# Two of four expert pairs take their second product from fp16 halves, and the first pair of sequences has its x transposed on TensorE

## The chip, the cores and the metric

One core of one Trainium2 chip. The metric is the device time of one execution in microseconds (us); the kernel before takes 165.37 us, the median of 3 runs (165.12 to 165.46).

## What is computed

Eight sequences of 512 tokens with 128 features go through one layer. x is layer-normalised to xn; the output is the sum of x, a gated linear attention of xn, and a mixture of experts of xn.

```python
xn = _layernorm(x, axis=-1)
x = x + attn(xn, w_qkv, w_swiglu, w_out) + ffn(xn, w_router, wi, wo)

# attn
q, k, v = split(einsum('btd,ed->bte', rms_norm(xn), w_qkv), 3)
w = exp(rms_norm(k)); kv = w * v
y = sigmoid(rms_norm(q)) * cumsum(kv, 1) / (cumsum(w, 1) + 1e-06)
u, g = split(einsum('bte,fe->btf', y, w_swiglu), 2)
attn = xn + einsum('btd,ed->bte', u * silu(g), w_out)

# ffn: 8 groups (one per sequence), 8 experts, 2 chosen per token, 64 slots each
dispatch, combine = routing(xn, w_router)
expert_in = einsum('gth,gtec->gech', xn, dispatch)
h = gelu(einsum('gech,ehf->gecf', expert_in, wi))
expert_out = einsum('gecf,efh->gech', h, wo)
ffn = einsum('gech,gtec->gth', expert_out, combine)
```

## The kernel before, in words

The eight sequences are worked on as four pairs (PAIRS, n = 0 to 3), each of G = 2 sequences of J = 4 tiles of 128 tokens. Every engine has its own hand-written list of steps, and the engines meet only through semaphores. A list is first_round, then middle_round for a = 1, 2, 3 with b = a - 1, then last_round. A middle round finishes pair b (attention scans, experts, output) while it starts pair a (load, normalise, projections, routing). "Round 1" below is middle_round(1). The order of each list, and the PSUM bank (of 8) that each step writes (the table at L150 to L159), are written out by hand; a step that takes over a bank waits for the step that read it last.

The steps that the text speaks of, by engine:

- **SyncE (SP), L225 to L296**, issues the DMAs in order: loads of x (L232), of w_qkv and the router (L235, L236), of wi (L243), of the small weights (L239, L240), of wo (L246); transpose_x (L252), a DMA transpose of the fp16 halves of xn of one sequence into xnT; transpose_D (L259); stores (L264).
- **TensorE, L299 to L662.** Where fp32 accuracy is wanted from fp16, an operand is held as a high half and a low half, and three of the four products of halves are summed (HALVES, L314). So do project (L380, q, k, v), route (L341, router logits), swiglu (L446), expert_up (L512, first expert product, 12 matmuls per expert). dispatch (L467) gathers tokens into expert slots, gates (L480) gathers their probabilities. expert_down (L537), the second expert product, is in fp32: for a pair ep of experts, 2 sequences, 4 blocks of F and 2 experts, 16 matmuls with 64 columns of weights (the hidden values) each; expert a of the pair writes PSUM partitions a*64 to a*64+63. attention_out (L552, fp32) and combine (L561) build the output. turn_w, turn_kv, turn_eq (L401, L413, L423) transpose tiles; keep_clock (L325) issues matmuls of a constant in the first round only, to keep TensorE busy.
- **ScalarE, L665 to L853.** round_wi (L692) rounds wi to its high half; copy_qkv (L704 to L707) reads a projection from PSUM, with the squares' sums; it waits for rms_xn. exp_qk (L722), log_den and inverse_den (L732, L744; 1/den by logarithm and exponential), tanh_gate (L749), copy_ein (L754), gelu (L764). The exponentials and gelu/tanh lie in different tables, loaded by L669 and L673.
- **VectorE, L856 to L1211.** statistics, mean_var, normalise_x (L907, writes xn); rest_w_in, rest_w_gate, rest_wi (low halves of weights); sum_w and sum_kv (L996, L1005, scans along tokens); denominator, den_by_inverse, first_mix, mix, y_high, y_low (L1052); gate_v, gate_u; copy_logits (L917), choose (L919 to L939), count, slots, place (L983, the dispatch matrix D), softmax; copy_gates, eo_high, eo_low (L1085, L1092, halves of the weighted expert output); finish (L1101).
- **GpSimd (POOL), L1214 to L1368.** variance, deviation (powers -1/2), high_x and low_x (L1280, L1285, fp16 halves of xn), rms_of_xn (L1274), counts_before (L1322 to L1336), mean_squares and rms (L1299, L1305), halves_p, weigh_v (L1311), add_x (L1293, the residual).

In the kernel before, x of a pair goes through high_x, low_x, transpose_x (DMA), and then project and route.

## Time and profile before

| | us |
|---|---|
| median of 3 runs (lowest, highest) | 165.37 (165.12, 165.46) |
| the profiled execution, its own time | 164.92 |
| its span, first to last instruction | 163.2 |
| TensorE busy (PE) | 147.1, 90% |
| VectorE busy (DVE) | 131.0, 80% |
| ScalarE busy (ACT) | 121.4, 74% |
| GpSimd busy (POOL) | 80.3, 49% |
| mean granted TensorE clock | 0.969 of full speed |

The profile is of one execution. A digit of the page's strips is the tenths of one of 40 equal slices; in the line of the granted clock it is tenths of full speed. Busy shares are averages over the span; matmuls are pipelined, so a busy PE is not PE at its peak. PEld is TensorE's weight load, which runs beside PE. The chain that ended last is followed back from the last instruction: at each step to what released it, or to the instruction before it on its engine. It is 61% PE, 10% POOL, 10% issue (time for which the profile shows no wait), 8% DVE, 6% DMA.

### The profile page before, as it was taken

What the parts mean: (1) busy time and instruction counts of PE and PEld (TensorE: products, weight loads), DVE (VectorE), ACT (ScalarE), POOL (GpSimd) and SP (SyncE); (2) the same over time, 40 slices, a digit from 0 to 9 for tenths busy, and PEclk for the clock granted to TensorE, in tenths of its full rate; (3) what the DMA queues carried; (4) which work ended last, traced back from release to release, by engine and by line L of the source; (5) the groups of instructions that cost most, each with busy time, mean ns of one, the idle gap of its engine ahead of it and who ended that gap; (6) DMA issues with size and microseconds to landing.
All of it is one profiled execution on the core that took longest, in us unless ns stands there. A gap on an engine that the chain in (4) does not pass through costs nothing.

```text
span 163.2 us, 4964 instructions
## 1 busy us (share of the span) xinstructions
PE 147.1 (90%) x1774; PEld 110.7 (68%) x1774; DVE 131.0 (80%) x332; ACT 121.4 (74%) x363; POOL 80.3 (49%) x126
## 2 busy tenths in 40 slices
PE   3394984899998999999999999999999999999991
PEld 0122431489885687798865897997847968988790
DVE  1788739499999995989998986999989956999531
ACT  3208987999937999899539999897389999893200
POOL 5388059970792269804860869118905695000000
PEclk9999567799999999999999999999999999999999
DMA  4986892912033004970060019910520079000004
GB/s 146 269 324 129 231 286 41 215 56 84 0 63 70 0 8 105 216 197 4 0 129 4 0 47 189 252 39 0 82 50 2 4 170 218 6 4 0 4 0 129
DMA packets 36472, 15.39 MB, mean 94 GB/s; under 512 B 25440, under 2 KB 34400, under 8 KB 36448
## 3 DMA queue, kind: packets, MB, share of 16 engines
q1 hardware_dynamic: 36448, 15.08, 38.6%
q8 instruction: 14, 0.23, 0.6%
q14 instruction: 10, 0.08, 0.2%
HBM read 6.69 MB, written 2.10 MB: 54 GB/s over the span
## 4 chain that ended last, share of the span: by engine, by line
PE 61%; POOL 10%; issue 10%; DVE 8%; DMA 6%; ACT 2%; SPq 1%; POOLq 0%; DVEq 0%; ACTq 0%
PE bank L537 14%; PE bank L512 10%; PE bank L561 7%; PE bank L380 6%; DMA wi_sb<-in_L_ffn_wi_dram 6%; PE bank L467 5%; PE bank L446 5%; POOL rqk L1305 4%; PE bank L552 4%; PE bank L401 2%; PE bank L341 2%; PE bank L413 2%; PE bank L423 2%; DVE wi_lo L883 2%; POOL kv L1311 2%
## 5 line engine op out<-in xcount | busy, mean ns | idle before, releaser
L537 PE MATMUL bank<-wo_sb,hid 128*64 128x128 f32 x512 | 31.5, 276 | 0.0
L537 PEld LDWEIGHTS bank<-wo_sb,hid 128*64 128x64 f32 x512 | 27.6, 137 | 2.6 <-issue 1.4
L764 ACT ACTIVATE hid<-bank 128x512 f32<-128x512 f32 x32 | 18.8, 597 | 10.7 <-PE bank L512 9.9
L512 PE MATMUL bank<-ein_hi,wi_hi 128*128 128x128 f16 x128 | 22.9, 220 | 0.1
L380 PE MATMUL bank<-w_in,xnT 128*128 128x384 f16 x96 | 21.1, 357 | 1.9 <-issue 1.6
L512 PE MATMUL bank<-ein_lo,wi_hi 128*128 128x128 f16 x128 | 22.8, 219 | 0.0
L512 PE MATMUL bank<-ein_hi,wi_lo 128*128 128x128 f16 x128 | 22.8, 219 | 0.0
L704 ACT ACTIVATE sq<-bank 128x128 f32<-128x128 f32 x64 | 18.6, 326 | 4.3 <-PE bank L380 4.3
L722 ACT ACTIVATE eqw<-qkv,rqk 128x128 f32<-128x128 f32 x64 | 19.4, 413 | 1.1 <-POOL rqk L1305 1.1
L467 PE MATMUL bank<-D,xh 128*128 128x512 f16 x64 | 17.2, 408 | 2.1 <-DVE D L983 2.1
L1305 POOL TENSOR_TENSOR rqk<-msq,minus_half 128x8 f32<-128x8 f32 x8 | 15.5, 1939 | 0.6
L704 ACT ACTIVATION_READ_ACCUMULATOR sq<-bank 128x1 f32 x64 | 15.7, 257 | 0.0
L380 PEld LDWEIGHTS bank<-w_in,xnT 128*128 128x128 f16 x96 | 9.3, 105 | 9.3 <-issue 4.5
L996 DVE TENSOR_TENSOR_SCAN wsum<-ones,bank 128x512 f32<-128x512 f32 x8 | 9.7, 1210 | 6.7 <-PE bank L401 6.7
L561 PE MATMUL bank<-eo_hi,DT 128*128 128x128 f16 x128 | 14.7, 219 | 0.0
L561 PE MATMUL bank<-eo_lo,DT 128*128 128x128 f16 x128 | 14.7, 219 | 0.0
L512 PEld LDWEIGHTS bank<-ein_hi,wi_hi 128*128 128x128 f16 x128 | 12.5, 98 | 2.7 <-issue 1.9
L907 DVE TENSOR_SCALAR xn<-xs,mv,rstd 128x128 f32<-128x128 f32 x32 | 13.2, 486 | 1.2 <-POOL rstd L1252 1.1
L706 ACT ACTIVATE qkv<-bank 128x256 f32<-128x256 f32 x32 | 14.2, 443 | 0.0
L707 ACT ACTIVATE qkv<-bank,rms_xn 128x128 f32<-128x128 f32 x32 | 14.0, 437 | 0.0
L512 PEld LDWEIGHTS bank<-ein_hi,wi_lo 128*128 128x128 f16 x128 | 12.5, 98 | 0.6
L561 PEld LDWEIGHTS bank<-eo_hi,DT 128*128 128x128 f16 x128 | 12.5, 98 | 0.2
(112 smaller groups left out, 352.6 us busy)
## 6 DMA issues: line engine op xcount, KB each, us to landing
xs<-in_L_attn_x_dram SPq DMA_DIRECT2D x8, 256.0 KB, 3.3
wi_sb<-in_L_ffn_wi_dram SPq DMA_DIRECT2D x1, 2048.0 KB, 9.3
out_dram<-out_sb SPq DMA_DIRECT2D x8, 256.0 KB, 2.9
wq_rows<-in_L_attn_w_qkv_dram SPq DMA_DIRECT2D x1, 192.0 KB, 3.9
ws_rows<-in_L_attn_w_swiglu_dram SPq DMA_DIRECT2D x1, 128.0 KB, 8.5
xnT<-xh SPq DMA_TRANSPOSE x8, 3.1
wo_rows<-in_L_attn_w_out_dram SPq DMA_DIRECT2D x1, 64.0 KB, 8.6
DT<-D SPq DMA_TRANSPOSE x4, 7.1
```

The costliest lines, as they stand in the source:

```text
L380: mm = pe.matmul(bank[PROJ_B[g][j]][:, 0:QKV], xnT[g][:, x_half, j * P:(j + 1) * P], w_in[:, w_half], start=(i == 0), stop=(i == 2))
L467: mm = pe.matmul(bank[EIN_B[g][m]][:], xh[:, g, m, j, :], D[:, g * J + j].rearrange("p e c -> p (e c)"), start=(j == 0), stop=(j == J - 1))
L512: mm = pe.matmul(bank[HID_B[e]][:, f], (wi_hi, wi_lo)[w_half][:, e, f], (ein_hi, ein_lo)[in_half][:, e].rearrange("p g c -> p (g c)"), sta ...
L537: mm = pe.matmul(bank[EO_B[ep]][a * C:(a + 1) * C, g * H:(g + 1) * H], hid[(2 * ep + a) % 4][:, k, g, :], wo_sb[:, 2 * ep + a, k, :], star ...
L561: mm = pe.matmul(bank[ACC_B[g]][:, j * P:(j + 1) * P], DT[:, g * J + j, ep, :], half[:, ep, g, :], start=False, stop=(ep == EP - 1 and i = ...
L704: nc.scalar.activation(sq[g][:, j, i], b[:, i * H:(i + 1) * H], ACT.Square, scale=float(H) ** -0.5, accum_out=ssq[g][:, j, i:i + 1])
L706: nc.scalar.activation(qkv[g][:, j, 0:2 * H], b[:, 0:2 * H], ACT.Copy)
L707: nc.scalar.activation(qkv[g][:, j, 2 * H:], b[:, 2 * H:QKV], ACT.Copy, scale=rms_xn[:, t:t + 1]).then_inc(qkv_read[g], 1)
L722: i = nc.scalar.activation(eqw[g][:, j, m], qkv[g][:, j, m * H:(m + 1) * H], ACT.Exp, scale=rqk[g][:, j, m:m + 1])
L764: nc.scalar.activation(hid[e % 4][:].rearrange("p k g c -> p (k g c)"), bank[HID_B[e]][:], ACT.Gelu_apprx_tanh).then_inc(hid_ready, 1)
L907: i = nc.vector.tensor_scalar(xn[:, t], xs[:, t], mv[:, t, 0:1], rstd[:, t:t + 1], ALU.subtract, ALU.mult)
L1305: nc.gpsimd.tensor_tensor(rqk[g][:].rearrange("p j n -> p (j n)"), msq[g][:].rearrange("p j n -> p (j n)"), minus_half[:], ALU.pow).then_i ...
```

## The change

Five things change together.

1. expert_down of the pairs ep = 1 and 3 (experts 2, 3, 6, 7) becomes expert_down16 for n = 1, 2, 3: hid and wo are held as fp16 halves, and three products of halves are summed. The halves of hid come from GpSimd (hid_high) and VectorE (hid_low); those of wo from ScalarE (round_wo) and VectorE (rest_wo) during round 1, into the room of wi_sb, whose contents are no longer needed then. ep = 0 and 2, and all of n = 0, stay in fp32.
2. For n = 0, x is transposed by TensorE from xn (first_transpose, 8 fp32 transposes), and ScalarE and VectorE make the halves from PSUM. The DMA transposes of n = 0 go; GpSimd's halves of x stay, for dispatch.
3. Half of round_wi (experts 1, 3, 5, 7) goes from ScalarE to GpSimd.
4. The orders of all five lists, the table of banks and the waits that follow from it are new. Round 1 has a list of its own; keep_clock is called 14 times with 2 matmuls each instead of 6 times with 16 in all.
5. res becomes a ring of two pairs, sq becomes fp16.

The core of the diff; what is left out is the rest of the new waits, which follow from the table of banks, and the lists of the last round:

```diff
+        wi_room = wi_sb[:].rearrange("p e f -> p (e f)").bitcast(F16).rearrange("p (n e k h) -> p n e k h", n=2, e=E, k=KF)
+        wo_hi, wo_lo = wi_room[:, 0], wi_room[:, 1]
...
-        res = sb("res", [P, PAIRS, GJ, H])
+        res = sb("res", [P, 2, GJ, H])
...
-        sq = [sb(f"sq{g}", [P, J, 2, H]) for g in range(G)]
+        sq = [sb(f"sq{g}", [P, J, 2, H], F16) for g in range(G)]
...
-        WARM_B, WARM_N = (7, 5, 4, 6, 5, 2), (3, 3, 3, 3, 2, 2)
+        WARM_B, WARM_N = (4, 7, 7, 2, 4, 7, 3, 4, 2, 6, 4, 7, 1, 6), (2, 2, 2, 2, 2, 2, 2, 2, 2, 2, 2, 2, 2, 2)
...
             def first_round():
+                load_x(0, 0)
                 load_x(0, 1)
-                load_x(0, 0)
                 load_w_in()
                 load_wi()
                 load_w_gate()
-                transpose_x(0, 0)
-                transpose_x(0, 1)
                 load_wo()
                 transpose_D(0)
...
+            def first_transpose(g):
+                pe.wait_ge(ident_ready, 1)
+                pe.wait_ge(xn_ready[g], 1)
+                for j in range(J):
+                    mm = pe.transpose(bank[XP_B[g]][:, j * P:(j + 1) * P], xn[:, g * J + j], ident[:])
+                mm.then_inc(xp_done[g], 1)
...
+            def expert_down16(n, ep):
+                pe.wait_ge(hid_lo_ready[DOWN16.index(2 * ep)], n)
+                pe.wait_ge(hid_lo_ready[DOWN16.index(2 * ep + 1)], n)
+                if n == 1:
+                    pe.wait_ge(wo_lo_ready, 4)
...
+                for g in range(G):
+                    for k in range(KF):
+                        for i, (h_half, w_half) in enumerate(HALVES):
+                            for a in range(2):
+                                e = 2 * ep + a
+                                mm = pe.matmul(bank[EO_B[ep]][a * C:(a + 1) * C, g * H:(g + 1) * H],
+                                               (hid_hi, hid_lo)[h_half][ring(n, e)][:, k, g, :],
+                                               (wo_hi, wo_lo)[w_half][:, DOWN16.index(e), k, :],
+                                               start=(g == 0 and k == 0 and i == 0), stop=(k == KF - 1 and i == 2),
+                                               skip_group_check=True)
+                mm.then_inc(eo_done, 1)
...
             def middle_round(a):
                 b = a - 1
                 dispatch(b, 1, 0)
-                dispatch(b, 0, 0)
                 turn_w(b, 0)
                 turn_eq(b, 0)
                 dispatch(b, 1, 1)
                 turn_kv(b, 0)
+                turn_eq(b, 1)
+                dispatch(b, 0, 0)
                 turn_w(b, 1)
                 dispatch(b, 0, 1)
-                gates(b)
-                turn_eq(b, 1)
                 expert_up(b, 0)
-                turn_kv(b, 1)
                 expert_up(b, 1)
                 expert_up(b, 2)
                 expert_up(b, 3)
+                gates(b)
                 expert_down(b, 0)
+                turn_kv(b, 1)
                 expert_up(b, 4)
-                expert_down(b, 1)
                 expert_up(b, 5)
+                expert_up(b, 6)
                 swiglu(b, 0)
-                expert_up(b, 6)
+                expert_down16(b, 1)
                 expert_down(b, 2)
                 expert_up(b, 7)
...
+            def first_high_xT(g):
+                act.wait_ge(xp_done[g], 1)
+                nc.scalar.activation(xnT[g][:, 0], bank[XP_B[g]][:], ACT.Copy).then_inc(xTh_ready[g], 1)
+
+            def round_wo(e):
+                act.wait_ge(wo_in, 16)
+                act.wait_ge(wi_lo_ready, E)
+                nc.scalar.activation(wo_hi[:, DOWN16.index(e)], wo_sb[:, e], ACT.Copy).then_inc(wo_hi_ready, 1)
...
             def middle_round(a):
                 b = a - 1
                 copy_ein(b, 1, 0)
+                log_den(b, 0)
+                inverse_den(b, 0)
                 copy_ein(b, 0, 0)
                 copy_ein(b, 1, 1)
-                log_den(b, 0)
                 copy_ein(b, 0, 1)
-                inverse_den(b, 0)
                 load_gelu_tanh()
...
+            def first_low_xT(g):
+                dve.wait_ge(xTh_ready[g], 1)
+                nc.vector.tensor_tensor(xnT[g][:, 1], bank[XP_B[g]][:], xnT[g][:, 0], ALU.subtract).then_inc(xT_first[g], 1)
+
+            def rest_wo(e):
+                dve.wait_ge(wo_hi_ready, RWO.index(e) + 1)
+                nc.vector.tensor_tensor(wo_lo[:, DOWN16.index(e)], wo_sb[:, e], wo_hi[:, DOWN16.index(e)],
+                                        ALU.subtract).then_inc(wo_lo_ready, 1)
+
+            def hid_low(n, e):
+                dve.wait_ge(hid_hi_ready[DOWN16.index(e)], n)
+                nc.vector.tensor_tensor(hid_lo[ring(n, e)][:], hid[e % 4][:], hid_hi[ring(n, e)][:],
+                                        ALU.subtract).then_inc(hid_lo_ready[DOWN16.index(e)], 1)
...
+            def hid_high(n, e):
+                pool.wait_ge(hid_ready, nth(n, E, e))
...
+                nc.gpsimd.tensor_scalar(hid_hi[ring(n, e)][:], hid[e % 4][:], 0.0, 1.0, ALU.add, ALU.mult).then_inc(hid_hi_ready[DOWN16.index(e)], 1)
+
+            def round_wi(e):
+                pool.wait_ge(wi_in, 16)
+                nc.gpsimd.tensor_scalar(wi_hi[:, e], wi_sb[:, e], 0.0, 1.0, ALU.add, ALU.mult).then_inc(wi_hi_by_pool, 1)
...
+                if n > 1:
+                    pool.wait_ge(out_ready[0], n - 1)
+                    pool.wait_ge(out_ready[1], n - 1)
+                nc.gpsimd.tensor_tensor(res[:, n % 2], xs[:], xn[:], ALU.add).then_inc(res_ready, 1)
```

The new lists where they bear on the steps of the prediction, in words. TensorE, first round: five keep_clock, turn_w_in, three keep_clock, both first_transpose, keep_clock, project(0,1,0), route(0), project(0,0,0), project(0,0,1), keep_clock, project(0,1,1), two keep_clock, turn_w_gate, the other projections with positions(0) before the last, two keep_clock. ScalarE, first round: copy_w_in, both first_high_xT, round_wi(0), copy_qkv of (0,0) and (1,0), exp_logits, copy_qkv(0,1), copy_w_gate, then the other copies with round_wi(2), (4), (6) among them, exp_qk twice. ScalarE, round 1: round_wo between the gelus, and the gelu and exponential tables loaded three times each instead of twice. VectorE, middle rounds: hid_low(2), den_by_inverse(1), hid_low(3), normalise_x(a,0), sum_kv(1), gate_v(0), normalise_x(a,1); hid_low(7), hid_low(6) stand after mix(1). GpSimd, first round: the halves of x, rms_of_xn, four round_wi with low_x(0,0) among them, counts_before, mean_squares and rms, add_x, weigh_v. GpSimd, middle rounds: hid_high(2), hid_high(3), the powers, high_x and low_x of sequence 0, rms_of_xn, high_x and low_x of sequence 1, hid_high(6), hid_high(7), then the rest as before.

## Rows read from the trace of the kernel before

**Rows 1.** Windows by round: length, busy us (instructions) of PE, PEld, DVE, ACT, POOL

```profile
31.26:65.38 34.12, 33.61 (x440) 26.63 (x439) 30.66 (x79) 29.90 (x92) 20.31 (x30) 1.00 0.24 55
65.38:99.63 34.25, 33.60 (x440) 26.77 (x439) 30.84 (x79) 29.02 (x89) 18.94 (x29) 1.00 0.35 78
99.63:133.53 33.90, 33.59 (x440) 26.76 (x439) 30.75 (x79) 28.85 (x89) 18.62 (x29) 1.00 0.38 80
133.53:163.20 29.67, 26.15 (x376) 22.38 (x374) 19.59 (x36) 14.62 (x23) 3.16 (x2) 1.00 0.26 58
```

**Rows 2.** Chain that ended last, third round: start us, length us, what

```profile
102.63 0.78 PE bank L480 x32
...
107.03 1.90 PE bank L537 x32
...
113.67 0.67 PE bank L512 x12
...
119.98 0.74 PE bank L341 x24
...
126.32 0.95 PE bank L552 x8
...
127.75 3.57 PE bank L561 x64
131.33 1.73 PE bank L467 x8
```

**Rows 3.** Timeline of VectorE, third round: start us, us, engine, line, operation

```profile
111.42 3.31 DVE L907 TENSOR_SCALAR xn<-xs,mv,rstd 128x128 f32<-128x128 f32 x8
...
120.76 0.23 DVE L917 COPY logits<-bank 128x64 f32<-128x64 f32 x1
...
123.81 0.68 DVE L1060 SCALAR_TENSOR_TENSOR gated<-th,bank 128x512 f32<-128x512 f32 x1
...
130.67 0.22 DVE L960 TENSOR_TENSOR probs<-expd,ersum 128x64 f32<-128x64 f32 x1
```

**Rows 4.** The page's granted TensorE clock, 40 slices of 4.08 us

```profile
PEclk9999567799999999999999999999999999999999
```

**Rows 5.** Timeline of the start, all engines

```profile
8.51 3.30 DVE L907 TENSOR_SCALAR xn<-xs,mv,rstd 128x128 f32<-128x128 f32 x8 [1.10 <-POOL rstd L1252]
...
26.59 3.44 PE L467 MATMUL bank<-D,xh 128*128 128x512 f16 x8 [2.12 <-DVE D L983]
...
28.07 4.88 ACT L722 ACTIVATE eqw<-qkv,rqk 128x128 f32<-128x128 f32 x16 [1.05 <-POOL rqk L1305]
```

**Rows 6.** Groups by line and shape: count, busy us, mean ns, idle before

```profile
L537 PEld LDWEIGHTS bank<-wo_sb,hid 128*64 128x64 f32 x512 | 27.6, 137 | 2.6 <-issue 1.4
...
L669 ACT ACT_TABLE_LOAD x8 | 10.3, 1283 | 0.9 <-PEq L1381 0.8
...
L552 PEld LDWEIGHTS bank<-w_back,s 128*128 128x128 f32 x64 | 7.7, 191 | 0.5 <-DVE s L1066 0.3 <-issue 0.2
...
L1052 DVE TENSOR_TENSOR y<-y,y 128x512 f16<-128x512 f32 x8 | 5.5, 682 | 0.1
...
L692 ACT ACTIVATE wi_hi<-wi_sb 128x512 f16<-128x512 f32 x8 | 4.9, 642 | 5.1 <-DMA wi_sb<-in_L_ffn_wi_dram 5.1
```

**Rows 7.** Timeline of GpSimd: start, then third round

```profile
13.72 2.09 POOL L1274 TENSOR_TENSOR rms_xn<-inv_sq,minus_half 128x8 f32<-128x8 f32 x1
...
112.64 0.66 POOL L1280 TENSOR_SCALAR xh<-xn 128x512 f16<-128x512 f32 x1
113.38 1.26 POOL L1285 TENSOR_TENSOR xh<-xn,xh 128x512 f16<-128x512 f32 x1
...
116.64 1.64 POOL L1274 TENSOR_TENSOR rms_xn<-inv_sq,minus_half 128x8 f32<-128x8 f32 x1
```

**Rows 8.** The page's DMA issues: size, median us to landing

```profile
wi_sb<-in_L_ffn_wi_dram SPq DMA_DIRECT2D x1, 2048.0 KB, 9.3
...
wo_rows<-in_L_attn_w_out_dram SPq DMA_DIRECT2D x1, 64.0 KB, 8.6
```

More of the change, by code:

```diff
@@ L625, in middle_round @@
-                combine(b, 0)
                 combine(b, 1)
             def last_round():
-                dispatch(3, 0, 0)
                 dispatch(3, 1, 0)
                 turn_w(3, 0)
+                dispatch(3, 0, 0)
                 turn_eq(3, 0)
                 dispatch(3, 1, 1)
+                turn_w(3, 1)
                 dispatch(3, 0, 1)
+                turn_kv(3, 0)
+                turn_eq(3, 1)
+                expert_up(3, 0)
+                expert_up(3, 1)
+                expert_up(3, 2)
@@ L659, in _ @@
             first_round()
-            for a in range(1, PAIRS):
+            round_1()
+            for a in range(2, PAIRS):
                 middle_round(a)
@@ L815, in middle_round @@
                 copy_qkv(a, 0, 2)
+                copy_qkv(a, 0, 3)
                 copy_qkv(a, 1, 0)
@@ L850, in _ @@
             first_round()
-            for a in range(1, PAIRS):
+            round_1()
+            for a in range(2, PAIRS):
                 middle_round(a)
@@ L1208, in _ @@
             first_round()
-            for a in range(1, PAIRS):
+            round_1()
+            for a in range(2, PAIRS):
                 middle_round(a)
```

574 lines of the change are left out of this document (411 added, 163 removed).

## The prediction

> **What bounds the kernel now.** I read the page's busy shares first (an average, TensorE ahead), then each engine's busy time by round, the chain of waits, and the engines' timelines. The span is cut where VectorE begins a pair's first scan: a start of 31.26 us, rounds of 34.12, 34.25 and 33.90, and an end of 29.67. In a round TensorE is busy 33.6, VectorE 30.8, ScalarE 29 to 30, GpSimd 19 to 20 [rows 1]. The chain through the third round is one unbroken list of matmuls [rows 2]: TensorE ends last there. VectorE is next, and close: from its scan at 99.63 to the end of its probabilities at 130.89 it hardly stops, with some 2 us free before the next scan [rows 1, 3]. The start is another regime: GpSimd's power results and ScalarE's copies set it, and TensorE's granted clock falls to 0.5 to 0.7 between 16.3 and 32.6 us [rows 4], a mixture of its levels 2.4 and 1.2 GHz; eight dispatch matmuls take 3.44 there and 1.73 later [rows 5, 2].
>
> **What leaves TensorE.** Pairs 1 and 3 of experts get 48 f16 matmuls where 16 f32 ones stand, for three of the four pairs of sequences (not pair 0). An f32 product of 16 takes 1.90 us, 0.119 each; the full-width f32 product takes 0.95 for 4, 0.238 each [rows 2]. That is exactly half: the two 64-column halves run side by side. If f16 does so too, 24 pairs at 0.67/12 = 0.056 us (a matmul of an up product, [rows 2]) make 1.34 us. Ends: 32 matmuls of the gates, four columns long, take 0.78 [rows 2], so 48 take 1.17 at least; not side by side they take 2.68; if each costs an f32 record's 1.90/32 = 0.059, 2.85. I take 1.40, next to the up product, the nearest row in type and length. Six products save 6 x 0.50 = 3.0 us of TensorE, 1.0 a round.
>
> **What VectorE gets.** Four hid_low in each of three rounds, like y_low an f32 less an f16 into f16: 0.682 us [rows 6], 0.61 from start to start by the same timeline, 2.4 a round. Round 1 (the stage that finishes pair 0) gets four rest_wo at that price instead; two first_low_xT lie in the start. So VectorE's round is 31.3 + 0.6 (the last finish) + 2.4 = 34.3 us, against TensorE's 33.9 - 1.0 = 32.9: what TensorE saves uncovers VectorE. One thing may come back. The eight of normalise_x took 3.31, the first four 1.22, before GpSimd's high half starts at 112.64, the rest 2.09 beside it [rows 3, 7]. sum_kv and gate_v now split them; if the second four escape GpSimd, VectorE's round is 33.4.
>
> **A middle round, walked through.** VectorE reaches normalise 12.5 us after the scan (11.8 before, [rows 1, 3]; two hid_low 1.2 and den_by_inverse 0.6 go ahead of it, sum_kv 1.1 behind). Then normalise 1.2, to 13.7; GpSimd's halves 0.66 + 1.26 [rows 7], 15.65; rms_of_xn, 1.64, now stands before the second half; with that half's 0.66 + 1.2 it is 19.2; DMA transpose 3.2 (116.64 to 119.98 with the wait, [rows 7, 2]), 22.4; router 0.74, 23.15. Before, the router ended at 120.72 - 99.63 = 21.1. TensorE gets there at 22.05, its sums plus 0.65 for the last ein copy (log_den and inverse_den now stand ahead of it on ScalarE, behind the wait for den; expert_up 0 is queued behind it) and 0.75 for the first x. VectorE gets there at 23.1. Three paths meet. Then: logits through choose 3.05 [rows 3]; counts and positions 2.4 (2.5 before, 123.81 to 126.32, [rows 3, 2]); combine 3.57, the gated product 0.95, a dispatch 0.87, transposes 0.45 (133.06 to 133.53) [rows 1, 2]. End: 34.4. Rounds 2 and 3 were 34.25 and 33.90: +0.65 together.
>
> **Round 1 and the end.** No f16 product yet in round 1. ScalarE gets four round_wo at 0.64 as round_wi, and two more table loads at 1.28 [rows 6]: 5.1 us on top of 29.9 in 34.12 [rows 1]. Part lies in its waits; by the same walk the round is 34.9, +0.8. GpSimd's hid_high, in the other rounds, cost 4 x 0.66 [rows 7]; its 15 idle us a round hide them, 2.6 us a round without that. In the end TensorE's list has one dispatch more after the scan (0.87) and 2 x 0.50 less: 29.4 against 29.67.
>
> **The start.** Two DMA transposes of x go; eight f32 transposes on TensorE (0.45 per four, double at the low level), two ScalarE copies of 0.6 and two VectorE differences of 0.68 come. Normalise begins at 8.51 as before, ends at 10.9 without GpSimd beside it (11.8 with, [rows 5]), and projections can begin near 12.7. But copy_qkv waits for rms_xn, whose power ended at 15.81 [rows 7]; now it ends at 15.3 to 15.6. From there to exp_qk ScalarE took 12.26, 1.05 of it waiting for rqk [rows 5] and up to 1.2 for projections; with the w_gate copies (0.6) added and the waits gone 10.6, at most 11.8. I take 10.6: exp_qk at 26.3 instead of 28.07. Four rounding steps of wi move to GpSimd (0.66 each) and delay its counts, so the dispatch matrix comes at 26.3 where dispatch began at 26.59 [rows 5]: no gain there, no loss. First scan: 26.3 + 2.45 + 0.75 = 29.5, so -1.8. The wo load moves some 10 us up on SP, behind wi. A 64 KB load behind wi took 8.6 us, wi itself 9.3 [rows 8]: the queue serves in order, I cost it at nothing; if wo shared evenly, wi would land up to 7 us later and the gain would go. transpose_D has two transposes less ahead of it on SP. The ring of two res buffers makes add_x, and weigh_v and the x loads behind it, wait for outputs of two pairs back, long done. sq in f16 comes from the same instructions and nobody reads it; no row prices the format; ScalarE's 5 idle us a round hide 0.3 on each of 16; I take zero.
>
> **The sum.** 29.5 + 34.9 + 2 x 34.4 + 29.4 = 162.6 against a span of 163.2. The profiled execution took 164.92, 1.72 more than its span, so 164.3; the median of the runs, 165.37, stands 0.45 above it. That gives **164.7 us**, own range 163.8 to 165.6. A measurement of this kernel tells about 0.2%, 0.33 us, from no change.
>
> **Rivals.** *Loads bind the halves (slower).* 48 half-width weight loads follow one another, and a product takes 2.6 to 2.85 us instead of 1.90. It decides once a load takes over 1.90/48 = 0.040 us. For it: an f32 load record of 64 columns lasts 0.137 us, of 128 columns 0.191 [rows 6], 0.054 for 64 columns more. Against: f32 has twice the bytes, and full-width f16 loads keep up with 0.056. Price against the forecast 6 x 1.3 = 7.8 us, of which idle time in the rounds takes up to half: 168.5 to 172. Chance 0.10.
> The Trainium skill says the same in "TensorEngine Tiling (Array Packing)", Restrictions and Gotchas: column tiling excludes the fast weight load. By "TensorE: Matmul & The Clock Gate", LDWEIGHTS, a plain load takes columns/1.2 ns; an estimate from it is 0.053 us for 64 columns and 2.56 us for 48, where the sum takes 1.40. The 0.054 agrees, but for f32 only.
>
> *VectorE becomes the bound (slower).* Place: normalise and hid_low beside GpSimd's streams, which the four hid_high lengthen. Price: the second four of normalise took 2.09 for 1.22; the same ratio on four hid_low is 1.7 us a round at most, and I take 1.0: 29.5 + 35.9 + 2 x 35.4 + 29.9 = 166.1 of span, 168.3. It decides from a VectorE round of 34.4 on. Chance 0.20, 165.7 to 168.3.
> The Trainium skill, "GPSIMD Engine Reference", Specifications, says that GpSimd shares SBUF interfaces with VectorE, in contention with its two-port modes and with two SBUF inputs; the trace agrees for normalise, 2.09 against 1.22, and y_low's rows lie beside no stream.
>
> *Rounds at TensorE's floor (faster).* If the three paths that meet at 23 us come earlier, rounds are 34.1, 33.2, 33.2 and the end 29.0: 161.2. For it: TensorE runs without a gap now [rows 2]. Against: VectorE's 33.4 to 34.3. Between that and the forecast, chance 0.22.
>
> *The start gives nothing.* The clock is low when the new work arrives [rows 4]. 28 clock-keeping matmuls of 512 columns instead of 16, at 3.44/8 = 0.43 each then [rows 5], stand in TensorE's queue ahead of the projections and of turn_w_gate; copy_w_gate waits, and exp_qk begins at 28 again: 166.6. Chance 0.12.
>
> **How the numbers follow.** Forecast 0.36, the others 0.10, 0.20, 0.22, 0.12. Faster than 165.04: 0.25 of the forecast's 0.36 and all of the floor case, 0.47. Within 0.33 us: 0.09 of the forecast and 0.04 of its neighbours, 0.13. Slower: 0.40. The range, 162.0 to 168.2, leaves out the load rival and the tail of the floor case, some 0.15.
>
> **What would show it.** Right: f16 products of 1.3 to 1.6 us; VectorE's first scan near 29.5 and exp_qk near 26.3; rounds of 34 to 35 in which VectorE is busy over 32 us and TensorE idle 1 to 2. Wrong: an f16 product over 1.9, hid_low over 0.9, rounds under 33.5, a first scan after 31.

## The result and the profile after

The changed kernel takes 170.69 us (median of 4 runs, 170.18 to 171.24) against 165.25 (164.91 to 165.46): ratio 1.0362, interval 1.0314 to 1.0410; the medians differ by 5.4 us. A few executions, of several kernels, fell into a slower state; ratios and medians here are of the others. Its profiled execution took 170.63 us, with a span of 168.9. The windows by round of the kernel after, cut as in [rows 1] where VectorE begins a pair's first scan (columns as there; the three figures behind them are the granted TensorE clock, the share of the DMA engines and GB/s):

```profile
29.01:66.12 37.11, 33.20 (x438) 26.56 (x435) 33.11 (x85) 35.08 (x102) 21.70 (x30) 1.00 0.33 68
66.12:102.53 36.41, 32.87 (x472) 26.09 (x473) 32.76 (x84) 27.34 (x82) 20.22 (x32) 1.00 0.33 68
102.53:139.02 36.49, 32.90 (x471) 25.78 (x470) 33.79 (x83) 28.90 (x88) 22.12 (x33) 1.00 0.34 74
139.02:168.90 29.88, 26.13 (x412) 22.17 (x410) 21.98 (x40) 15.21 (x27) 7.22 (x9) 1.00 0.27 63
```

Against [rows 1]: the start 29.01 for 31.26 (-2.25), the rounds 37.11, 36.41 and 36.49 for 34.12, 34.25 and 33.90 (+2.99, +2.16, +2.59), the end 29.88 for 29.67 (+0.21). The sum is 5.70, the spans' difference. In the middle rounds TensorE works 0.7 us less than before and stands idle 3.5 us, where it was idle 0.3 to 0.7.

The chain of waits of the kernel after, in its last stage, shows the price of a product from halves; the groups by shape show its weight loads and the new subtraction:

```profile
153.74 1.46 PE bank L628 x48
...
158.50 1.34 PE bank L628 x48
```

```profile
L628 PEld LDWEIGHTS bank<-wi_sb,hid_hi 128*64 128x64 f16 x192 | 8.3, 110 | 1.8 <-issue 1.7
L1045 DVE TENSOR_TENSOR hid_lo<-hid,hid_hi 128x512 f16<-128x512 f32 x12 | 7.8, 679 | 0.0
```

48 matrix products in 1.34 to 1.46 us, where the f32 product took 1.90 [rows 2]; a low half of hid costs VectorE 0.68. Where a middle round goes is seen by cutting it at the logits. First the kernel before, third round, then the same of the kernel after (windows, columns as above):

```profile
99.63:120.76 21.13, 20.82 (x301) 17.25 (x300) 20.65 (x52) 16.11 (x34) 11.14 (x13) 1.00 0.51 106
120.76:133.53 12.77, 12.77 (x141) 9.51 (x140) 10.10 (x28) 12.74 (x56) 7.47 (x16) 1.00 0.15 37
```

```profile
102.53:127.61 25.08, 21.91 (x324) 17.42 (x323) 24.12 (x57) 18.71 (x49) 16.12 (x20) 1.00 0.45 96
127.61:139.02 11.41, 10.99 (x149) 8.36 (x148) 9.67 (x26) 10.19 (x42) 6.00 (x13) 1.00 0.09 27
```

Ahead of the logits 3.95 us are lost, behind them 1.36 won. The reader should look at the third and the first busy figure of the first row of the kernel before: VectorE was busy 20.65 of those 21.13 us, and TensorE 20.82. Both were full. That is so in the kernel before; in the kernel after VectorE is busy 24.12 of 25.08 us in the third round, and in the second 23.10 of 25.02. The timelines of VectorE and of GpSimd in that stretch, third round, kernel after, and the step at which VectorE's list and the router meet in the second round:

```profile
106.52 1.75 DVE L1224 TENSOR_TENSOR ya<-kvsum,rden 128x512 f32<-128x512 f32 x1
...
114.83 0.68 DVE L1045 TENSOR_TENSOR hid_lo<-hid,hid_hi 128x512 f16<-128x512 f32 x1
...
117.05 1.14 DVE L1098 TENSOR_SCALAR xn<-xs,mv,rstd 128x128 f32<-128x128 f32 x4 [0.33 <-POOL rstd L1515]
...
125.19 1.28 DVE L1045 TENSOR_TENSOR hid_lo<-hid,hid_hi 128x512 f16<-128x512 f32 x2
...
127.61 0.23 DVE L1108 COPY logits<-bank 128x64 f32<-128x64 f32 x1
```

```profile
91.14 0.22 DVE L1108 COPY logits<-bank 128x64 f32<-128x64 f32 x1 [0.74 <-PE bank L371]
```

```profile
106.01 1.71 POOL L1578 TENSOR_TENSOR kv<-eqw,qkv 128x512 f32<-128x512 f32 x1
...
114.83 2.19 POOL L1515 TENSOR_TENSOR rstd<-var_eps,minus_half 128x8 f32<-128x8 f32 x1
...
121.70 0.62 POOL L1544 TENSOR_SCALAR xh<-xn 128x512 f16<-128x512 f32 x1
```

In the third round normalising begins 14.5 us after the scan (11.8 before) and the logits 25.1 (21.1 before, [rows 3]). The first mix takes 1.75 us beside GpSimd's weighing of v; GpSimd's power takes 2.19 beside a low half of hid (1.65 in the kernel before); x's second half starts only at 121.70. The second round has no such collision on its mix (0.68), normalises at 13.8, and still has its logits at 25.0: there VectorE waits 0.74 us for the router.

The start, from the timeline of ScalarE and the page's clock line, kernel after:

```profile
25.70 2.44 ACT L852 ACTIVATE eqw<-qkv,rqk 128x128 f32<-128x128 f32 x8
```

```profile
PEclk9999978999999999999999999999999999999999
```

ScalarE's exponentials begin at 25.70 (28.07 before, [rows 5]) and the granted clock stays at 0.7 or more in this execution, where it fell to 0.5 [rows 4]; profiles of other kernels here with the same start show a lowest digit of 5 too.

### The profile page after: what moved, and what is told of

Its sections match the earlier page's. It is cut to its first block, busy times and chain, and to the rows that moved or that the text cites. A ratio compares the mean times of both kernels' runs of the same rounds, so it can differ in the third digit from the quotient of the medians.

```text
span 168.9 us, 5249 instructions
## 1 busy us (share of the span) xinstructions
PE 144.1 (85%) x1890; PEld 109.2 (65%) x1890; DVE 142.1 (84%) x350; ACT 123.8 (73%) x367; POOL 91.5 (54%) x142
## 3 DMA queue, kind: packets, MB, share of 16 engines
q1 hardware_dynamic: 34336, 14.56, 37.1%
## 4 chain that ended last, share of the span: by engine, by line
PE 21%; POOL 11%; ACT 10%; issue 8%; DVE 4%; DMA 4%; POOLq 0%; DVEq 0%; ACTq 0%; SPq 0%
PE bank L606 4%; DMA xnT<-xh 4%; PE bank L555 3%; ACT eqw L852 3%; POOL rstd L1515 3%; PE bank L579 2%; PE bank L414 2%; ACT sq L834 2%; PE bank L597 2%; PE bank L628 2%; PE bank L489 2%; PE bank L510 2%; POOL hid_hi L1499 1%; POOL res L1560 1%; POOL xh L1549 1%
## 5 line engine op out<-in xcount | busy, mean ns | idle before, releaser
L895 ACT ACTIVATE hid<-bank 128x512 f32<-128x512 f32 x32 | 17.8, 599 | 8.4 <-PE bank L555 8.0
L414 PE MATMUL bank<-w_in,xnT 128*128 128x384 f16 x96 | 19.4, 332 | 5.1 <-DMA xnT<-xh 3.1
L834 ACT ACTIVATE sq<-bank 128x128 f16<-128x128 f32 x64 | 18.7, 328 | 6.2 <-PE bank L414 5.4
L579 PE MATMUL bank<-wo_sb,hid 128*64 128x128 f32 x320 | 19.6, 275 | 0.6 <-DVE kvsum L1196 0.6
L579 PEld LDWEIGHTS bank<-wo_sb,hid 128*64 128x64 f32 x320 | 17.3, 137 | 2.0 <-issue 1.5
L1499 POOL TENSOR_SCALAR hid_hi<-hid 128x512 f16<-128x512 f32 x12 | 7.6, 645 | 17.3 <-ACT hid L895 17.2
L414 PEld LDWEIGHTS bank<-w_in,xnT 128*128 128x128 f16 x96 | 8.4, 98 | 11.5 <-issue 4.0
L555 PEld LDWEIGHTS bank<-ein_hi,wi_hi 128*128 128x128 f16 x128 | 12.5, 98 | 4.5 <-ACT ein_lo L884 3.1
L1572 POOL TENSOR_TENSOR rqk<-msq,minus_half 128x8 f32<-128x8 f32 x8 | 13.5, 1682 | 0.5
L555 PEld LDWEIGHTS bank<-ein_hi,wi_lo 128*128 128x128 f16 x128 | 12.5, 98 | 0.2
L489 PE MATMUL bank<-y,w_gate 128*128 128x512 f16 x48 | 11.7, 379 | 1.1 <-issue 1.1
L606 PEld LDWEIGHTS bank<-eo_lo,DT 128*128 128x128 f16 x128 | 12.5, 98 | 0.0
## 6 DMA issues: line engine op xcount, KB each, us to landing
wi_sb<-in_L_ffn_wi_dram SPq DMA_DIRECT2D x1, 2048.0 KB, 10.6
```

Of the source, the lines that this page charges most:

```text
L414: mm = pe.matmul(bank[PROJ_B[g][j]][:, 0:QKV], xnT[g][:, x_half, j * P:(j + 1) * P], w_in[:, w_half], start=(i == 0), stop=(i == 2))
L489: mm = pe.matmul(bank[(U_B, V_B)[a][g]][:], w_gate[:, w_half, a * H:(a + 1) * H], y16[g][:, y_half], start=(i == 0), stop=(i == 2))
L555: mm = pe.matmul(bank[HID_B[e]][:, f], (wi_hi, wi_lo)[w_half][:, e, f], (ein_hi, ein_lo)[in_half][:, e].rearrange("p g c -> p (g c)"), sta ...
L579: mm = pe.matmul(bank[EO_B[ep]][a * C:(a + 1) * C, g * H:(g + 1) * H], hid[(2 * ep + a) % 4][:, k, g, :], wo_sb[:, 2 * ep + a, k, :], star ...
L606: mm = pe.matmul(bank[ACC_B[g]][:, j * P:(j + 1) * P], DT[:, g * J + j, ep, :], half[:, ep, g, :], start=False, stop=(ep == EP - 1 and i = ...
L834: nc.scalar.activation(sq[g][:, j, i], b[:, i * H:(i + 1) * H], ACT.Square, scale=float(H) ** -0.5, accum_out=ssq[g][:, j, i:i + 1])
```

## The experiments

Ratios are to the kernel before, measured beside each on the same chip; the changed kernel stands at 1.0362. Theory A was that the new order of the steps costs the time, B that VectorE's sum of work does, C the halves of hid; D came out of the first eleven runs. Unless a diff says otherwise, an edit is made to the changed kernel.

### Which part of the change costs: f32 products in the new orders, and the start alone

```diff
-expert_down16(b, 1); expert_down16(b, 3); hid_high; hid_low; round_wo; rest_wo
+expert_down(b, 1); expert_down(b, 3)
```

> The changed kernel with its orders, banks and start, but every second product in f32: the high and low halves of hid, the halves of the output weights and the products from them are gone (GpSimd and VectorE have some 2.6 us less to do per round, TensorE 0.9 to 1.0 us more). Theory A: the chain ahead of normalising is as long, less the low halves' part in it, 0 to 1 us per round, and TensorE's longer products lie partly in its waits: 168 to 170.5 us, so the orders alone cost some 3 to 5 us over the kernel before and the halves little. Theory C: the halves are what costs, and without them the time is that of the kernel before with the new start, 164.5 to 166. Theory B: as C, or better, 163 to 165.

1.0426 (1.0373 to 1.0478). The windows by round of this kernel:

```profile
28.69:63.87 35.18, 33.33 (x440) 26.79 (x439) 29.89 (x80) 31.95 (x94) 19.95 (x29) 1.00 0.30 65
63.87:101.48 37.61, 34.09 (x440) 26.54 (x439) 30.96 (x80) 28.61 (x86) 19.30 (x29) 1.00 0.33 71
101.48:139.09 37.61, 34.21 (x439) 26.38 (x438) 31.29 (x79) 28.99 (x88) 19.89 (x29) 1.00 0.34 73
139.09:170.40 31.31, 27.00 (x380) 22.86 (x378) 20.04 (x36) 15.29 (x27) 4.68 (x5) 1.00 0.26 59
```

Slower than the changed kernel. Given the new orders, the halves save 1.1 to 1.4 us in each of the last three stages (37.61 to 36.41 and 36.49, 31.31 to 29.88) and cost 1.9 in round 1 (35.18 to 37.11), where the output weights are split. Against the kernel before, the orders cost some 3.5 us per middle round, with VectorE busy only 0.1 to 0.5 us more than there. C falls; A's number was 168 to 170.5, so the orders alone are worse than A had it. Cut at the logits, second and third round:

```profile
63.87:89.86 25.99, 22.50 (x308) 17.73 (x307) 21.45 (x54) 19.00 (x48) 13.16 (x16) 1.00 0.43 92
101.48:127.47 25.99, 22.62 (x308) 17.66 (x307) 21.70 (x53) 19.39 (x50) 14.08 (x17) 1.00 0.44 93
```

With none of VectorE's new work in them, normalising begins 14.7 and 14.5 us after the scan and the logits come at 26.0. VectorE is idle over 4 us of that stretch; in the third round it waits 1.54 us for GpSimd's power, which takes 2.18 here too, and 0.99 for the router. So the late logits of the new orders are not the price of the subtractions.

The kernel before, with the new start alone:

```diff
-transpose_x(0, 0); transpose_x(0, 1)
+first_transpose(g); first_high_xT(g); first_low_xT(g); round_wi(1, 3, 5, 7) by GpSimd
```

> The kernel before (165.25 us) with the new start alone: pair 0's x transposed by TensorE, half of wi's halves by GpSimd, the orders of the first stage as in the changed kernel; rounds, banks and f32 second products as before. If the start is worth what its first scan shows (29.0 us against 31.3) and the rounds follow it: 162.7 to 163.5 us. If the first round takes it back (its x arrives late, as in the changed kernel, where statistics waited 1.1 us on it): 164.0 to 165.2.

1.0049 (1.0023 to 1.0075), 165.25 us. The first scan comes at 30.03, round 1 takes 35.15 (34.12 before): VectorE's second sum waits 1.3 us for the transpose of v, which GpSimd weighs behind adding x. In round 3 (35.18) the next x is late: 0.26 and 0.95 us of waiting on its load ahead of the statistics, in rounds whose code did not change. Two steps put back:

```diff
-add_x(0); weigh_v(0, 0); halves_p(0)
+halves_p(0); weigh_v(0, 0); add_x(0)
```

> The kernel before with the new start, as in the run of the start alone, with two steps put back as the kernel before has them or near it: GpSimd weighs v of pair 0's first tiles ahead of adding x (with the add first, VectorE's second scan waited 1.3 us), and in the first round TensorE turns the first weights behind one dispatch instead of two. f32 second products, rounds as before. If the start's gain was lost at these two places: first scan at 29.0 to 29.4, round 1 34.0 to 34.6, so 162.9 to 164.2 us, 1.0 to 2.2 under the kernel before. If the start's gain can't reach the end, because a later load of x takes it back: 164.5 to 166.

1.0019 (0.9968 to 1.0070), 164.50 us. Windows by round:

```profile
0.00:29.43 29.43, 19.58 (x101) 9.29 (x102) 20.56 (x62) 17.90 (x74) 20.54 (x44) 0.91 0.63 185
29.43:64.71 35.28, 35.00 (x444) 27.46 (x443) 30.83 (x79) 30.05 (x92) 20.27 (x31) 0.98 0.30 66
```

The first scan is 1.8 earlier, and round 1 takes 1.2 of it back: the scan is not what round 1 needs last. TensorE is busy 35.00 of its 35.28 us (33.61 before), and the granted clock is 0.98; in the round's first 3.57 us it is 0.80, with TensorE busy throughout. VectorE's denominator and second sum wait 0.89 and 0.61 us for transposes on TensorE, though v was weighed 1.5 us before its transpose began. The start is no gain, with or without the mended steps.

### Single steps of the order

```diff
 sum_kv(b, 0)
+sum_w(b, 1)
 den_by_inverse(b, 0); first_mix(b, 0); mix(b, 0)
-sum_w(b, 1)
```

> The changed kernel (170.7 us) with one line moved: in the two middle rounds VectorE runs the second tile group's sum scan ahead of the first group's inverse product, first mix and mix, as the kernel before has it. Theory A (a chain of dependent steps, stretched where a VectorE operation with two SBUF inputs meets a GpSimd stream): the first mix then misses the weighing of v and takes 0.7 us instead of 1.75, the steps behind it come 1.0 earlier, each of the two rounds gets 0.7 to 1.0 shorter, 168.7 to 169.3 us. Theory B (VectorE's sum of work sets the rounds, whatever the order): the same operations in all, so at most the 1.0 us of stretch per round, and the place where it was lost doesn't matter; it can't be told from A here, unless nothing is won. Theory C (the halves of hid set the chain): no change, 170.7.

1.0345 (1.0295 to 1.0394). The mix takes 0.68 to 0.69 again, as expected, but the rounds are 36.45 and 35.95: the collision was real and worth 0 and 0.5 us, and A's 168.7 to 169.3 us missed (170.12).

```diff
-hid_low(b, 2); den_by_inverse(b, 1); hid_low(b, 3); normalise_x(a, 0)
+den_by_inverse(b, 1); normalise_x(a, 0); hid_low(b, 2); hid_low(b, 3)
```

> The changed kernel with the low halves of hid of experts 2 and 3 moved behind the first half of the normalised x, in the two middle rounds. Theory A: the power of the deviation runs alone (1.65 us instead of 2.19) and normalising starts 0.5 to 0.8 earlier; the chain over x's halves, the transpose, the logits and the counts follows, 0.4 to 0.8 per round, 169.1 to 169.9 us. Theory B: the work is only exchanged, 170.4 to 170.9. Theory C: the product from halves comes later by up to 1 us, and the time is the same or 1 to 2 us longer.

1.0467 (1.0431 to 1.0504), slower by 1.3 us than the changed kernel: A missed. Normalising starts 0.5 earlier in one round and not at all in the other, and the halves come later. The rounds are 36.47 and 38.42; ahead of the logits of the longer one the granted clock reads 0.94, so part of the loss may be the clock's.

### The whole chain begun earlier

```diff
 low_x(a, 1); rms_of_xn(a)
+add_x(a)
 load_x(a + 1) ahead of transpose_D(a)
+statistics(a); mean_var(a)
 den_by_inverse(b, 0); first_mix(b, 0); mix(b, 0)
```

> The changed kernel with the chain over the next pair's x begun earlier in the two middle rounds, all operations kept: GpSimd adds x right after x's halves and not beside the scans, SyncE then loads the next pair's x ahead of the transposes of D, VectorE takes statistics, mean and variance behind the first three operations of the round, normalises from 7 us on, and GpSimd takes the deviation ahead of the high halves of hid. Theory A (the loss is the length of that chain: 13.8 to 14.5 us to normalising, 10.5 to 11.2 on to the logits, then 11.4 to the next scan, while TensorE works 33 of 36.4 us): normalising starts 4 to 6 us earlier, TensorE's waits on the transposed x go, and each of the two rounds takes 33.3 to 34.5 us in place of 36.4: 164.5 to 166.5 us. Theory B (VectorE's sum of work): it has the same 32.8 us to do, so nothing or little, 169 to 171. Theory C (the halves of hid hold the chain): the high halves come later by the moved steps, 170 or more.

1.065 (1.0563 to 1.0736), 175.16 us: A, which expected 164.5 to 166.5, falls. With the first round's two moves added:

```diff
+load_x(1) ahead of transpose_D(0)
+rest_wo(3); rest_wo(6)
 copy_logits(1)
-rest_wo(6); rest_wo(3)
 finish(0, 1)
```

> The same with two more moves in the first round: the loads of pair 1's x stand ahead of the transpose of pair 0's D, and two of the four subtractions of the output weights' low halves (2.4 us between the last steps of round 1) are put ahead of the logits, where VectorE waits. Theory A: round 1 gets 0.9 shorter at its statistics and 1.5 at its end, 162.2 to 165.0 us, so that the kernel before (164.6) is reached. If the first round is held by something else (its extra table loads, its rounding of the weights): as the kernel without these two moves.

1.0608 (1.053 to 1.0687), 175.20 us: A missed here too. The timelines of this last kernel, VectorE and then GpSimd, in round 1, show one reason:

```profile
48.19 2.66 DVE L1236 SCALAR_TENSOR_TENSOR y<-nt,ya 128x512 f32<-128x512 f32 x1
```

```profile
47.71 2.60 POOL L1563 TENSOR_TENSOR res<-xs,xn 128x1024 f32<-128x1024 f32 x1
```

VectorE's mix of two operands in SBUF takes 2.66 us instead of 0.69: it ends half a microsecond after GpSimd's addition, as if it had stood still until that was done. In the middle rounds of the first of the two, normalising came at 8.8 to 9.0 instead of 13.8 to 14.5, but TensorE then waited 2.3 us for the low halves of hid, which the edit had put behind x on GpSimd and VectorE, and the logits came at 26.6 and 26.7. A wait took the place of the one removed; the runs don't separate the two reasons further. The same idea on the kernel before:

```diff
+statistics(a); mean_var(a)
 copy_gates(b); den_by_inverse(b, 0); first_mix(b, 0)
+add_x(a)
 counts_before(a)
```

> The kernel before with the same move in its second and third round: x added right behind its halves, the next pair's x loaded ahead of D's transpose, statistics, mean and variance and normalising earlier; f32 products, old start. Theory A: in this kernel TensorE is the path of a round (1.5 to 2 us idle of 34), so only its few waits can go, 0 to 1 us per round, 162.5 to 164.6 us; a gain of 4 us or more would say that the chain bound the kernel before as well.

1.043 (1.0349 to 1.0511): rounds of 37.88 and 37.80 where 34 stood. The second of them in two windows, cut at the logits:

```profile
104.54:128.13 23.59, 21.29 (x302) 17.30 (x300) 22.43 (x51) 17.60 (x43) 12.49 (x13) 1.00 0.37 74
128.13:142.34 14.21, 13.85 (x138) 9.92 (x139) 10.27 (x30) 11.72 (x49) 7.33 (x15) 0.88 0.14 33
```

Two things made it longer. Ahead of the logits (23.59 us for 21.13) VectorE is busy 22.43 for 20.65, with the same operations: beside GpSimd's moved addition one of them takes 2.84 us instead of 0.68. Behind them the granted clock reads 0.88 and the stretch takes 14.21 us for 12.77; the round before it shows the same, 0.88 and 14.29. So this run says that this one move costs more than it gives, not that no other order of the old list could gain.

### Two chains to the logits

```diff
-hid_low(n, e)
-(hid_hi, hid_lo)[h_half]
+(hid_hi, hid_hi)[h_half]
```

> The changed kernel without the low half of hid: VectorE's subtraction is left out (four per round in three rounds, 0.68 us each, 8.2 us of VectorE's work) and the product takes the high half in its place, so TensorE and GpSimd do the same work as before. Theory A: of each middle round only what stands ahead of normalising counts, the stretched power (0.5 us) and the waits beside it, 0.5 to 1.2 us per round, 168.3 to 169.7 us. Theory B: 2.7 us of VectorE's work leave each of three rounds, 162.5 to 164.5 us. Theory C: GpSimd's high halves stay, 169 to 170.

1.0328 (1.0284 to 1.0371): B, which expected 162.5 to 164.5, falls in its plain form; A's and C's numbers fit (169.73 us). The rounds are 35.26 and 36.50, with VectorE at 30.44 and 31.47 us of work: 2.3 us less work in each, 1.15 and 0 us gained.

```diff
-y_high; y_low; denominator(b, 1); statistics(a); mean_var(a); eo_high; hid_low x2; normalise_x(a, 0)
+statistics(a); y_high; mean_var(a); denominator(b, 1); y_low; eo_high; normalise_x(a, 0); hid_low x2
-low_x(a, 0); rms_of_xn(a); high_x(a, 1)
+low_x(a, 0); high_x(a, 1); low_x(a, 1); rms_of_xn(a)
-project(a, 0, 3); route(a)
+route(a); project(a, 0, 3)
```

> The changed kernel, all operations and transfers kept, the orders of its two middle rounds changed at what stands ahead of the logits: VectorE takes statistics, mean and variance ahead of the low half of y and the second denominator; normalises the first half of x ahead of the low halves of hid and the second half right behind them; GpSimd takes x's second halves ahead of the power for the rms; TensorE takes the router's product one projection earlier. x is added where it was. Theory A (the loss lies in the order of the steps from the first scan to the logits: 25.0 us in place of 21.1, with VectorE 23.1 to 24.1 and TensorE 21.9 us busy in them): normalising starts at 11.7 to 12.5 in place of 13.8 to 14.5, the logits come at 22.4 to 23.5, and the two rounds take 34.4 to 35.2 us each: 166.2 to 168.5 us. Theory B (VectorE's sum of work): 23 us of it stand ahead of the logits in any order, so under 1 us per round, 168.7 to 170.7. Theory C (the halves of hid): they come as late or 0.5 us later, 170 or more.

1.039 (1.0339 to 1.0441): A's number missed. Normalising does start 1.6 and 1.8 us earlier (12.2 and 12.7), but the logits come at 25.4 and 25.9, because VectorE's own list now ends there; its last low halves of hid waited 0.5 us for GpSimd's high halves, which stand behind x's and the rms power.

```diff
+load_x(1) ahead of transpose_D(0); halves of wo[3] and wo[6] by GpSimd
-round_wo(3); round_wo(6); rest_wo(6); rest_wo(3)
```

> The same, and in the first round pair 1's x is loaded ahead of the transpose of pair 0's D, and the halves of two of the four output weights are made by GpSimd (3.6 us) while it waits for the statistics, in place of ScalarE (1.3 us) and of VectorE's last steps in that round (2.4 us). Theory A: the wait of 1.1 us on x goes and round 1 ends 1.0 to 2.4 earlier: 164 to 167 us. If GpSimd's streams hold VectorE's sums there: no gain or up to 1 us longer than without.

1.0398 (1.0339 to 1.0457), 171.98 us, where A expected 164 to 167. Round 1 falls from 37.19 to 36.17, the gain that was expected there, and round 2 takes it back (36.81 to 38.47): its statistics waited up to 1.7 us for the load of x, and TensorE 1.9 for a low half of hid.

So either chain alone can be shortened without a gain. Both at once, the two edits in one kernel:

> The mended order of the middle rounds and the low half of hid left out (the product takes the high half in its place), that is the run without the low half and the run of the mended order in one. Alone they gave 169.7 and 172.0 us, against 170.7. Theory D (two chains of nearly equal length lead to the logits: VectorE's own list, 23 to 24 us of work, and the deviation, x's halves, the two transposes and the router; shortening one leaves the other): together the logits come at 22.6 to 23.8 us after the scan and the two rounds take 34.2 to 35.3 us, 165.5 to 168.2 us in all. If the low halves cost only where they stand (1 us in all, as alone): 171 to 172.

1.0182 (1.0116 to 1.0248), 168.13 us, at the upper edge of D's range. Windows of its second round, and of its third up to the logits:

```profile
66.45:101.54 35.09, 32.93 (x472) 26.29 (x473) 31.00 (x81) 27.21 (x82) 21.39 (x32) 1.00 0.32 72
101.54:124.69 23.15, 21.11 (x320) 17.07 (x319) 22.47 (x53) 17.43 (x41) 17.01 (x20) 1.00 0.47 102
```

Over the kernel before: 3.6% as changed, 3.3% without the low half, 3.9% in the mended order, each with an interval of some 0.5% either way, and 1.8% with both. Alone neither edit gives a change that can be told; together they give 1.8%, some 3 us: the logits wait for the later of two chains that were nearly equally long. D holds in the rounds (35.1 and 35.2, logits at 23.0 and 23.2). They are still 0.8 and 1.3 us longer than in the kernel before, and round 1 is 3.6 longer; no run here shows what holds these. The remedy that computes everything:

```diff
-hid_low(n, e) on VectorE
+hid_low(n, e) on GpSimd
```

> The mended order with the low halves of hid made by GpSimd (1.2 to 1.3 us each in place of VectorE's 0.68), all rounds, so that everything is computed and VectorE has 2.7 us less per round. Theory D: VectorE's list ends at 23, but x's halves come 1 to 2 us later on GpSimd, which also holds some of VectorE's operations: 34.8 to 36.5 us per round, 167 to 170.5. If GpSimd becomes the chain: 172 or more.

1.0488 (1.0428 to 1.0549), 173.19 us: D's number missed. VectorE's third round has 35.15 us of work without these subtractions, more than with them (34.37 in the mended order): beside GpSimd's longer streams the first half of normalise_x takes 2.79 us instead of 1.14.

### The old order: more for VectorE, less for TensorE

To the kernel before, hid's halves added and used by nobody:

```diff
+hid_high(b, 2); hid_high(b, 3)
 variance(a)
+hid_low(b, 2); hid_low(b, 3)
 gate_v(b, 0)
```

> The kernel before with the making of hid's halves added and not used: in its rounds 2 and 3 GpSimd rounds four hid tiles and VectorE subtracts them, two behind the normalising of x and two behind the second mix; the products stay in f32. Theory D (from the scan to the logits VectorE is busy 20.6 of 21.1 us, so it has no room): each of the two rounds gets 2.0 to 2.7 us longer, 169.2 to 170.6 us. If VectorE has room there, because TensorE sets the round: 165.2 to 166.5.

1.0378 (1.0309 to 1.0447), 170.92 us, 0.3 over D's range. GpSimd's half of it alone:

```diff
+hid_high(b, 2); hid_high(b, 3); hid_high(b, 6); hid_high(b, 7)
```

> The same with GpSimd's rounding alone, no subtraction by VectorE: four streams of 0.6 us per round on GpSimd in its idle stretches. If GpSimd's streams by themselves hold VectorE up: 1 to 2 us per round, 167 to 169. Theory D: 165.2 to 166.0, so that the run before less this one is VectorE's share.

1.0029 (0.999 to 1.0068), 165.46 us: nothing that can be told. The windows up to the logits, third round, of the first and then the second of these kernels:

```profile
104.55:128.64 24.09, 21.18 (x302) 17.33 (x300) 23.79 (x56) 17.65 (x43) 15.37 (x17) 1.00 0.43 92
```

```profile
99.56:120.83 21.27, 20.73 (x301) 17.31 (x300) 20.94 (x51) 15.51 (x32) 14.06 (x17) 1.00 0.48 105
```

Four subtractions of 0.68 add 2.85 us to VectorE's work there and 2.82 to the stretch, in which VectorE stays full. VectorE has no room ahead of the logits. The medians say 2.7 per round (170.92 less 165.46, two rounds), but that isn't VectorE's share alone: in the first kernel's second round the stretch is 24.74 us, and behind the logits the granted clock falls:

```profile
90.40:104.55 14.15, 13.79 (x138) 9.88 (x139) 10.17 (x29) 11.51 (x47) 7.66 (x16) 0.88 0.14 35
```

Its gelus also waited for the subtractions, up to 1.8 us. Has TensorE room?

```diff
-hid[e % 4] in f32 for e in 2, 3, 6, 7
+hid16[e % 2], written in f16 by the gelu; products from hid16 with wo_hi and wo_lo
+halves of wo by GpSimd in round 1
```

> The kernel before with the same two second products of pairs 1 to 3 from fp16, and nothing added for VectorE or ScalarE: ScalarE writes those four hid tiles in fp16 at once, the low half of hid is left out of the product (32 matrix products in place of 48), and the output weights' halves are made by GpSimd in two idle stretches of round 1 (7 us). Orders as in the kernel before. Theory D (to the logits VectorE sets the round, behind them TensorE): the product takes 0.9 to 1.0 us in place of 1.97, the stretch to the logits gets at most 0.5 shorter, the 12.8 us behind them 0.9 to 1.1, so 1.0 to 1.5 in each of rounds 2 and 3 and 0.5 to 2 at the end, less up to 0.5 for GpSimd's streams in round 1: 161.5 to 163.2 us. If the products from fp16 are no gain because something other than TensorE sets the stretch behind the logits too: 164.5 to 165.5.

1.0077 (1.0037 to 1.0116), 165.92 us: D's number missed, and the miss is the finding. Windows: rounds 1 and 2, round 3 up to the logits, behind them, and the end:

```profile
30.56:67.09 36.53, 33.93 (x440) 26.79 (x439) 33.45 (x79) 29.24 (x88) 27.98 (x38) 1.00 0.26 55
67.09:101.54 34.45, 31.97 (x440) 25.17 (x439) 30.83 (x79) 28.88 (x89) 18.91 (x29) 1.00 0.39 76
101.54:122.74 21.20, 20.05 (x301) 16.37 (x300) 20.73 (x51) 16.07 (x35) 11.14 (x13) 1.00 0.50 108
122.74:135.50 12.76, 11.95 (x141) 8.71 (x140) 10.11 (x28) 12.73 (x56) 7.55 (x16) 1.00 0.15 37
135.50:164.30 28.80, 24.93 (x376) 20.75 (x374) 19.58 (x36) 14.41 (x23) 3.09 (x2) 0.98 0.26 59
```

TensorE has 1.6 us less in a middle round (32.0 of work for 33.6), and the round is as long as before to 0.2 us, ahead of the logits and behind them. Only the end gains, 0.87 us; round 1 loses 2.4, with GpSimd's streams in it and VectorE busy 33.45 for 30.66. The unbroken list of matmuls of [rows 2] was no bound: it was as long as the others, and could be shortened by 1.6 us at its second products without a gain. That is not all of TensorE's list: ahead of the logits the chain of this run goes along VectorE's list and then through attention_out, projections and router (3.7 us). Behind the logits ScalarE is busy 12.73 of 12.76 us, before and now, while the chain of waits names two powers of 1.64 us on GpSimd; which of them sets that stretch was not tried.

No version here beat the kernel before; the nearest is the new start with two steps put back, 1.0019 (0.9968 to 1.0070).

## Why the prediction was wrong

- **Where the sum missed.** Round 1 took 2.2 us more than forecast, the middle rounds 2.0 and 2.1 more, the end 0.5 more, the start 0.5 less: 168.9 for 162.6.
- **The middle round, walked through, is the step that failed.** The paths were to meet some 23.1 us after the scan; the logits came at 25.0 and 25.1. The walk has VectorE reach normalise_x at 12.5, from its old place plus and minus the operations moved; it came at 13.8 and 14.5. Mean and variance, done 9.7 us after the scan before, are done at 11.2 and 11.9, as the low half of y (0.6) now stands ahead of them, in one round the mix takes 1.1 longer, and short waits are added; the power behind them takes 2.19 for 1.65. The steps from there, over x's halves, the transposes and the router, took 11.2 and 10.6 us for a forecast of 10.65, so the delay stays. That this comes from the order and not from the new work is shown by the run with f32 products: normalising at 14.5 to 14.7, logits at 26.0, rounds of 37.61. Statistics put earlier brought normalising to 12.2 and 12.7, but not the logits: VectorE's own list was as long. Behind the logits the forecast of 11.25 was near: 11.4.
- **What VectorE gets** failed with it. The pieces were priced rightly (0.68 for a low half, 1.14 and 1.17 for the halves of normalise_x, clear of GpSimd as hoped). But in "VectorE's round is 31.3 + 0.6 + 2.4 = 34.3" the 31.3 is the time from the scan to the probabilities, waits included, and the 2 us free before the next scan are taken as room for the subtractions. They stand ahead of the logits, where VectorE had none: in the old order work added there lengthened the stretch one for one, 2.82 us for 2.85. How much of the changed kernel's loss is due to this stays open: leaving the subtractions out alone gained 1.15 us in one round and nothing in the other, and some 3 us in all only together with the mended order.
- **What bounds the kernel.** "TensorE ends last there" is what the chain showed, and not what bounds a middle round: 1.6 us less of TensorE's second products changed nothing. Ahead of the logits VectorE was as full, 20.65 of 21.13 us.
- **The f16 product** held: 1.34 to 1.46 us for the 1.40 taken. In the new orders the halves are worth 1.1 to 1.4 us per stage. The load rival is out: 48 loads fit into that time. The estimate from the Trainium skill's "TensorE: Matmul & The Clock Gate", LDWEIGHTS, and "TensorEngine Tiling (Array Packing)", Restrictions and Gotchas, 2.56 us, does not agree with the trace; the measurement decides.
- **Round 1** was forecast at 34.9 and took 37.1; the output weights' halves are 1.9 of that (35.18 without them), two of the four subtractions at its end.
- **The end** (29.4 forecast, 29.88) and **the start** (29.5 forecast, 29.01) were near as milestones. The exponentials began at 25.70, where the forecast took 26.3 and its own terms add up to 25.9 to 26.2. But the start's gain doesn't reach the end of round 1: alone it is worth nothing. The rival "the start gives nothing" was right in this, for another reason than the one it named.
- **The rival "VectorE becomes the bound"** named one of the two chains and was given 0.20. Its place was wrong (the collisions fell on the first mix and the power, not on normalise_x and the low halves), and its price of 1.0 us per round was added to a base which took VectorE's waits for room. Without the collision on the mix the two rounds were 0 and 0.5 us shorter. The floor rival, which needed the three paths early, is out.

## What to carry to other kernels

An engine that the chain of waits names from end to end may still have time to give: look in each stretch for a second engine that is as full, and price an edit by what it adds there, to the whole stretch and not to the busy time. A new order is an edit of its own: here it cost more than the work that came with it, and a walk through it must follow the steps that other engines wait for (mean and variance), not only the list of the busiest one. Where two chains meet at one step, an edit to either alone looks worthless, and only the two together show it. A milestone that comes earlier counts only if the next stage was waiting for that milestone last.

## What the runs showed of the hardware

Column-tiled f16 products of 64 columns ran at 0.028 to 0.030 us each (48 in 1.34 to 1.46 us; 32 in the last run's shorter product cost 1.01), at about half the price of a full-width one (0.056, [rows 2]), with weight-load records of 110 ns that overlap.

A VectorE operation with both operands in SBUF that began beside a GpSimd stream of two operands ended some 0.55 us after that stream's end: 1.75 us for 0.68 beside 1.71 of GpSimd's, 2.66 for 0.69 beside 2.60, 2.84 for 0.68 beside 2.60. Where VectorE's began first or together, GpSimd's was the longer one: 1.71 for 1.28 when weighing v, 2.60 for 2.36 when adding x, 2.19 for 1.65 for the power. The Trainium skill, "GPSIMD Engine Reference", Specifications, names the shared SBUF interfaces and VectorE's two SBUF inputs as a case; the trace agrees. GpSimd's rounding with one input, four times 0.6 us per round, cost the kernel nothing that can be told (1.0029).

In two versions of the old order, TensorE was busy 21.2 to 21.3 of the 23.6 to 24.7 us ahead of the logits, and in three of their four middle rounds the granted clock of the stretch behind them then read 0.88, between its levels of 1.2 and 2.4 GHz: 14.15 to 14.29 us, where 12.77 stood at 1.00. In the changed kernel, with TensorE busy 21.9 of 25.0 to 25.1 us there, it stayed at 1.00.
